# One tile's low part in 77 blocks: from GpSimd to VectorE, through a second exponential in the shared PSUM bank

## The diff under test

`is_halved(step)` picks the even step of certain blocks in groups 1 to 14: six blocks in even groups, five in odd ones, 77 in all. In these, ScalarE takes the exponentials of the step's first tile a second time, after both steps' own, and writes them into the shared bank; VectorE subtracts the high part from there to make that tile's low part, after its second maximum of the block; GpSimd makes the low part of the other tile only. TensorE waits for the copy before it overwrites the score buffer, and for VectorE's low part before the product with V. The copies take their places in the order of the shared bank.

```diff
+COPY_AT = [[0, 1, 4, 6, 8, 10], [0, 7, 9, 10, 11]]
+def is_halved(step):
+    g, s = step // STEPS, step % STEPS
+    return 0 < g < GROUPS_OF_QUERIES - 1 and s % 2 == 0 and s // 2 in COPY_AT[g % HALVES]
@@ bank_order
+            if is_halved(2 * (g * BLOCKS + b)):
+                order.append(("COPY", 2 * (g * BLOCKS + b)))
@@ gpsimd
             def low_part(step):
                 s = slots(step)
+                if is_halved(step):
+                    s = slice(s.start + 1, s.stop)
                 pool.wait_ge(p_ready, step + 1)
                 pool.tensor_tensor(prob_lo[:, s, :], prob[:, s, :], prob_hi[:, s, :], ALU.subtract).then_inc(lo_pool, 1)
@@ tensor: scores(step)
                 if step >= 2:
                     pe.wait_ge(p_ready, step - 1)
+                if step >= 2 and is_halved(step - 2):
+                    pe.wait_ge(bank_ready, USE["COPY", step - 2] + 1)
@@ tensor: p_times_v(step)
                 pe.wait_ge(lo_pool, step + 1)
+                if is_halved(step):
+                    pe.wait_ge(bank_free, USE["COPY", step] + 1)
@@ scalar
+            def copy_step(step):
+                act.wait_ge(bank_free, USE["COPY", step])
+                act.activation(bank, sc[step % 2][:, 0, :], ACT.Exp, scale=SCALE).then_inc(bank_ready, 1)
@@ scalar: run(block_n)
                 exp_step(2 * block_n)
                 exp_step(2 * block_n + 1)
+                if is_halved(2 * block_n):
+                    copy_step(2 * block_n)
                 if b < BLOCKS - 1:
                     seed(2 * block_n + 3)
@@ vector
+            def copied_low(step):
+                s = slots(step).start
+                dve.wait_ge(bank_ready, USE["COPY", step] + 1)
+                dve.wait_ge(p_ready, step + 1)
+                dve.tensor_tensor(prob_lo[:, s, :], bank, prob_hi[:, s, :], ALU.subtract).then_inc(bank_free, 1)
@@ vector: run(block_n)
                 if not final:
                     reduce_max(g + 1, 2 * b + 1)
+                if is_halved(2 * block_n):
+                    copied_low(2 * block_n)
```

## The program it belongs to

```python
def attn(x, context, Wq, Wk, Wv, Wo, bo):            # H = 8, D = 64
    q = (x @ Wq).reshape(B, Nq, H, D)                # Nq = 1024
    k = (context @ Wk).reshape(B, Nkv, H, D)         # Nkv = 6404
    v = (context @ Wv).reshape(B, Nkv, H, D)
    sim = jnp.einsum('bihd,bjhd->bhij', q, k) * SCALE
    attn = jax.nn.softmax(sim, axis=-1)
    out = jnp.einsum('bhij,bjhd->bihd', attn, v).reshape(B, Nq, H * D)
    return out @ Wo + bo

x = x + attn(layernorm(x), ctx_768, ...)
x = x + ffn(layernorm(x), ...)
```

## Baseline

| | before |
|---|---|
| time, median of 3 (lowest to highest) | 918.54 us (915.63 to 919.12) |
| profiled execution: time, span | 918.74 us, 916.9 us |
| PE busy | 885.3 us, 97% |
| POOL busy | 829.5 us, 90% |
| ACT busy | 708.2 us, 77% |
| DVE busy | 601.3 us, 66% |
| chain that ended last | PE 71%, POOL 19%, DVE 6%, ACT 3% |
| L478 POOL prob_lo, x416 | 762.8 us, 1863 ns each |
| L1255 DVE maximum of a pair, x368 | 450.1 us, 1223 ns each |
| L1256 DVE the same, last (short) pairs, x31 | 22.0 us, 709 ns each |
| L1052 ACT exponentials, x416 | 396.9 us, 1006 ns each |
| L1070 ACT seed, x192 | 188.4 us, 981 ns each |

### Profiler output for the unedited kernel

How to read it: one execution, slowest core, us unless ns; L and a number is a source line. 1 busy time by engine, 2 the same in 40 slices (tenths; PEclk the granted TensorE clock), 3 DMA queues, 4 the chain that set the end, 5 groups by cost and what they waited for, 6 DMA issues and landing times.

```text
span 916.9 us, 31495 instructions
## 1 busy us (share of the span) xinstructions
PE 885.3 (97%) x14429; PEld 537.1 (59%) x14429; DVE 601.3 (66%) x647; ACT 708.2 (77%) x804; POOL 829.5 (90%) x470
## 2 busy tenths in 40 slices
PE   6998999999999999999999999999999999999987
PEld 4333665656666566666566665666566665666554
DVE  3876767676676667676666667676766667675414
ACT  4987878787787778787787878787887878787874
POOL 6698998999899998999999988999899988999993
PEclk7999999999999999999999999999999999999998
DMA  8000000000000000000000000000000000000000
GB/s 210 1 1 2 2 2 2 3 2 3 3 3 2 3 2 3 2 3 3 3 2 2 2 3 3 3 2 3 2 2 2 3 3 2 25 3 3 2 1 24
DMA packets 8028, 7.86 MB, mean 9 GB/s; under 512 B 1432, under 2 KB 6808, under 8 KB 7896
## 3 DMA queue, kind: packets, MB, share of 16 engines
q1 hardware_dynamic: 7464, 4.67, 2.0%
q10 hardware_dynamic: 432, 1.18, 0.4%
HBM read 5.33 MB, written 0.52 MB: 6 GB/s over the span
## 4 chain that ended last, share of the span: by engine, by line
PE 71%; POOL 19%; DVE 6%; ACT 3%; issue 1%; DMA 1%; DVEq 0%; POOLq 0%
PE sc L716 21%; POOL prob_lo L478 16%; PE accs L750 10%; PE mx L565 9%; PE accs L752 8%; PE accs L755 8%; PE sc L736 4%; DVE part_max L1255 4%; PE accs L549 2%; POOL V L431 1%; ACT prob L1052 1%; PE accs L551 1%; PE accs L553 1%; DVE o_norm L1357 1%; ACT V L985 1%
## 5 line engine op out<-in xcount | busy, mean ns | idle before, releaser
L478 POOL TENSOR_TENSOR prob_lo<-prob 128x1024 bf16<-128x1024 f32 (+1 forms) x416 | 762.8, 1863 | 55.7 <-ACT prob L1052 53.3
L1255 DVE TENSOR_REDUCE part_max<-mx 128x1 f32<-128x1024 f32 x368 | 450.1, 1223 | 223.6 <-PE mx L565 223.1
L1052 ACT ACTIVATE prob<-sc 128x1024 f32<-128x1024 f32 (+1 forms) x416 | 396.9, 1006 | 140.2 <-PE sc L736 140.0
L750 PE MATMUL accs<-V,prob 128*128 128x65 bf16 x3264 | 306.3, 193 | 9.1 <-POOL prob_lo L478 7.0
L752 PE MATMUL accs<-V,prob 128*128 128x64 bf16 x3264 | 304.4, 194 | 0.0
L750 PEld LDWEIGHTS accs<-V,prob 128*128 128x128 bf16 x3264 | 228.4, 98 | 64.3 <-issue 33.6
L716 PE MATMUL sc<-q_hi,K 64*128 64x512 bf16 (+1 forms) x1664 | 245.9, 374 | 0.0
L752 PEld LDWEIGHTS accs<-V,prob 128*128 128x128 bf16 x3264 | 232.4, 97 | 0.2
L755 PE MATMUL accs<-V,prob_lo 128*128 128x65 bf16 x3264 | 231.5, 193 | 0.0
L1070 ACT CAST sc<-shift 128x1024 f32<-128x1024 bf16 x192 | 188.4, 981 | 6.1
L716 PE MATMUL sc<-q_lo,K 64*128 64x512 bf16 (+1 forms) x832 | 156.9, 374 | 0.0
(11 more groups left out here) (243 smaller groups left out, 520.1 us busy)
## 6 DMA issues: line engine op xcount, KB each, us to landing
V<-in_ctx_dram ACTq DMA_DIRECT2D x3, 384.0 KB, 6.2
V<-in_ctx_dram SPq DMA_DIRECT2D x3, 384.0 KB, 8.2
V<-in_x_dram SPq DMA_DIRECT2D x2, 256.0 KB, 7.3
K<-in_L_xattn_Wo_dram SPq DMA_DIRECT2D x2, 256.0 KB, 9.6
ctx_lo<-in_x_dram SPq DMA_DIRECT2D x1, 512.0 KB, 4.2
V<-in_L_xattn_Wq_dram SPq DMA_DIRECT2D x1, 256.0 KB, 7.5
out_dram<-xnT_lo SPq DMA_DIRECT2D x1, 256.0 KB, 2.3
out_dram<-V SPq DMA_DIRECT2D x2, 128.0 KB, 1.9
```

The lines of the kernel that those rows point to most:

```text
L478: pool.tensor_tensor(prob_lo[:, s, :], prob[:, s, :], prob_hi[:, s, :], ALU.subtract).then_inc(lo_pool, 1)
L750: pe.matmul(acc4[:, qt, :], hi, V[:, off:off + DH + 1], start=t == 0 and qt == 0, stop=False, skip_group_check=True)
L1052: act.activation(p, sc[step % 2][:, :, 0:score_columns(step)], ACT.Exp, scale=SCALE).then_inc(p_ready, 1)
L1255: return dve.tensor_reduce(part_max[:, qts[0], piece:piece + 1], b[:, :, :], AX.XY, ALU.max)
```

## Timing with the edit

The edit cost 1.4% of the run time.

The changed kernel takes 930.0 us (median of 6 runs, 927.75 to 932.42); the kernel before, run beside it, takes 917.79 us. The ratio is 1.0136, with a 95% interval of 1.0118 to 1.0154: slower by 12.2 us.

A forecast was written before the change was run, and what follows sets the result against it. The prediction took TensorE to bound the kernel where the change acts: 20.3 us of stalls plus 1.4 us for the division less 3.1 us of GpSimd relief gave +18.6 us, or 937 us, range 922 to 945.

The forecast's parts named there:

- Step 1: Odd groups: TensorE bounds the kernel and waits about 0.44 us for GpSimd's low parts; relief returns 3 us over seven groups.
- Step 2: Block after a copied one: VectorE's subtraction delays the next maximum, so TensorE stalls about 0.29 us for the mx bank.
- Step 3: Copied blocks in groups 1 to 14: 70 of 77 stall TensorE, seven before a short maximum do not; 20.3 us.
- Step 4: Block 0 of each group: the copy pushes the division back, about 0.1 us x 14 = 1.4 us more.
- The rival: VectorE's subtraction comes some 0.3 us earlier, TensorE never waits for mx: 915 us; no separate chance (within 0.5%: 12%).

## Review

### Why the prediction was right, and which terms were off

The prediction was slower, 937 us, with a range of 922 to 945. The kernel takes 930.0 us against 917.8 us: the direction and the mechanism held, and the step was 12.2 us, not 18.6.

**The main cause of the slower time: VectorE's 0.69 us subtraction stands ahead of the maximum that frees `mx`.** With the copies and all their waits kept, but a subtraction of 8 columns (0.17 us) in the place of that of 512, and GpSimd back at its full work, the kernel took 917.68 us, no different from the 918.77 us of the kernel before. GpSimd's relief by itself makes the kernel faster: 913.87 us. So what is added costs about 16 us (930.0 less 913.9, two runs set side by side), which the relief's 4 to 5 us only partly pays back. The traces give the same: groups 1 to 14 take 728.2 us with the whole change and 711.8 us with the relief alone, 16.4 us more, and 56 waits of about 0.27 us with seven short ones of 0.15 us make 16.2 us. In the trace, TensorE's two pairs of matmuls for the maxima (buffer `mx`) in the block after a copied one stand 2.01 us apart instead of 1.74 us. The products of the first pair end at 416.93, and their maximum starts only at 417.28, behind a subtraction that started at 416.67. The Trainium skill, page "PSUM — Partial Sum Buffer", section "Engine vs sequencer instructions", says that VectorE's queue is strictly first in, first out; the trace agrees, with 0.35 us between the products and their maximum where the kernel before had 0.04 us.

**Step 1, TensorE bounds the kernel and GpSimd's relief is worth little (3 us): right, a little low.** With GpSimd's low part of one tile left out in each of the 77 steps and nothing put in its place, the time fell by 0.47% (interval 0.32 to 0.62%), that is 4.3 us. The odd groups gained 0.44 us each on average (0.40 to 0.46), as the prediction had read from the lengths of two groups (0.44 us). What it missed is group 14, which gained 0.6 us; it has no keys or queries of a next head to make, so TensorE is less loaded there. Together that is 3.6 us; whatever the time shows beyond it lies outside the groups that were changed. 90% busy did not make GpSimd the bound.

**Step 2, the price of one wait of TensorE for `mx`: 0.29 us forecast, 0.25 to 0.28 us measured (0.24 us behind block 0).** Two small errors in it cancel. The handovers on ScalarE and VectorE were quicker than I placed them: from the start of the exponentials to the end of the delayed maximum I had 4.46 us, and it was 4.28 us (414.21 to 418.49). But TensorE was also ready for its pair earlier than I took it to be: the chain of waits gave 414.30 in the kernel before, and the instruction itself started at 414.14. In the timeline the slack of `mx` before the change was about 0.08 us (the maximum ended at 414.06), where I had 0.24 us. A start time from the chain and one from the timeline are not the same thing when both enter one difference.

**Step 3, the number of waits: 70 forecast, 56 measured, and this is the term that was mis-sized.** I let each of the 77 copied blocks pay by itself, but for the seven that are followed by a short last block, which I put at nothing. An even group has six copied blocks and five waits; an odd one has five and three, and a short one of 0.15 us in its last block. The second of two copied blocks in a row is free, as TensorE's wait has already moved its next `mx` pair back by 0.27 us while ScalarE goes on at its old times. With the 21 blocks left out that should be free or nearly so, 56 copies instead of 77, the time was 928.85 us, ratio 1.0125 beside 1.0136, and groups 1 to 14 became no shorter: 729.0 us beside 728.2, since the odd groups lost their short wait and 0.30 us of GpSimd's relief with it. Counted this way, with about 0.01 us more that each wait costs behind the pair, the groups add up: 5 x 0.28 = 1.4 us in an even group (50.8 to 52.2 us measured), and 3 x 0.28 + 0.15 - 0.44 = 0.55 us in an odd one (0.56 us measured).

**Step 4, 1.4 us more for a division pushed back in block 1 of each group: did not come.** Behind the copied block 0 the `mx` pairs stand 0.24 us further apart and the next block starts 0.02 us later, 0.26 us in all: no more than behind the others.

**The rival, that VectorE's subtraction comes early enough and TensorE never waits,** was wrong by little: the subtraction starts about 0.17 us earlier than forecast, where 0.3 us were needed, and 0.27 us of stall in each of 56 blocks is enough. ScalarE's seed, which I held to be just in time, was: in the block read it ends at 417.57 and the scores that need it start at 417.64, and the kernel with copies and no long subtraction shows no cost for it.

The next place in VectorE's order is no better. Put behind the first maximum of the next block, the subtraction no longer delays `mx`, but the product with V waits for it, and the kernel took 944.4 us. VectorE is idle for 30% of the time, yet in neither of the two orders did the 0.69 us fit between the copy (there at about 416.64 in block 6 of the even group read) and TensorE's two needs, `mx` free and the low part ready. Not tried: a subtraction of half the columns, or copies in blocks that are followed by a key or query product, where the order of the shared bank stands in the way.

### What to carry to other kernels

Moving work from an engine that is 90% busy to one that is 66% busy is judged by the deadlines inside one block, not by the shares: here the engine that was relieved bounded almost nothing (4 us of 918), and the engine that took the work had a buffer with about 0.1 us of slack to free. Price each added instruction by what stands behind it in its engine's queue, and price repeated stalls in a row by following the schedule through: here a bounding engine that had waited once met the next one late and did not wait again, but with the subtraction one place later it waited 0.33 us every time. To tell which of several added instructions costs, shrink one to a few columns and keep all its waits.

### What the runs showed of the hardware

VectorE's subtraction and GpSimd's ran beside each other with no sign of contention. All of VectorE's 77 subtractions lie wholly within one of GpSimd's of 128x1024, and those took 1892 to 1897 ns each; the median of GpSimd's is 1892 ns in the kernel before and 1892 ns in the changed one (longest 2342 and 2343 ns). VectorE's 512-column one takes 690 to 693 ns each of 77 times, one operand from PSUM and one from SBUF. The Trainium skill, page "Perfetto Trace Analysis", section "Optimizing Scalar/DVE Operations", warns that the two engines share an SBUF read port, so that moving work between them might not help; the change indeed did not help, but these durations show no cost of a shared port here, and the reason was the order on VectorE.

A second ScalarE pass directly behind the exponentials overlaps with them in the records: the two exponentials of block 6 run from 414.21 to 416.15, and the copy begins at 416.03, 0.12 us before their end. So 0.50 us of the copy's 0.61 us lie on the chain.
